# Basis sums of a group in two parts, with half of its x1 sums between them

### What does this kernel compute?

```python
# layer 1: relational convolution with 8 bases
W = jnp.einsum('rb,bio->rio', w_comp, weight)
h = jnp.einsum('ni,rio->rno', x, W)
node_repr = jax.ops.segment_sum(h[etypes, src], dst, num_segments=N_NODES) + h_bias
x1 = _layernorm(x + node_repr)
# layer 2: mean of neighbours
agg = jax.ops.segment_sum(x1[src], dst, num_segments=N_NODES)
out = _layernorm(x1 + x1 @ W_self + b_self + agg / deg[:, None] @ W_neigh)
```

### Which lines change?

The basis sums of a group run as chunks 0 to 3 and chunks 4 to 7, and the x1 sums of chunks 0 to 3 run between the two. The x1 sums of chunks 4 to 7 stay where all eight were, behind the turn of a part. The signal `z_done` stays behind the last basis sum, `rows_read` behind the last x1 sum. The wait for a free PSUM bank that opens the x1 sums moves with their first half. The wait for the group's rows stands ahead of the first half and is for all eight chunks, as before.

```diff
--- before.py
+++ after.py
@@ -2061,27 +2061,39 @@
                                                     wc_blk[:, :, :].rearrange("p c b -> p (c b)"), start=True, stop=True)
                         last.then_inc(w1.wc_ready, 1)
 
-                    def sum_group(g):
-                        after(pe, w1.z_copied, g - 1)
-                        pe.wait_ge(w1.a_ready, g + 1)
-                        rows_arrived(w1, g)
-                        for c in range(real_chunks(g)):
+                    def half_of(g, h):
+                        return range(h * HALF, min((h + 1) * HALF, real_chunks(g)))
+
+                    def sum_half(g, h):
+                        if h == 0:
+                            after(pe, w1.z_copied, g - 1)
+                            pe.wait_ge(w1.a_ready, g + 1)
+                            rows_arrived(w1, g)
+                        for c in half_of(g, h):
                             last = nc.tensor.matmul(zwins[g % 2][:, c // HALF, c % HALF // 2], slot_rows(g, c), a[:, g % 4, c],
                                                     start=(c % 2 == 0), stop=(c % 2 == 1 or c == real_chunks(g) - 1))
-                        last.then_inc(w1.z_done, 1)
-
-                    def early_sums(g):
-
-                        if g % 2 == 0:
-                            bank_free("pair", g // 2)
-                        if g == last_group:
-                            bank_free("single", g)
+                        if h:
+                            last.then_inc(w1.z_done, 1)
+
+                    def early_half(g, h):
+
+                        if h == 0:
+                            if g % 2 == 0:
+                                bank_free("pair", g // 2)
+                            if g == last_group:
+                                bank_free("single", g)
                         if not narrow(g):
-                            for c in range(real_chunks(g)):
+                            for c in half_of(g, h):
                                 last = nc.tensor.matmul(windows_of(g)[:, 0, c // 2],
                                                         wide_rows[:, g % WIDE_SLOTS, c, d:2 * d], oh1[:, g % 6, c],
                                                         start=(c % 2 == 0), stop=(c % 2 == 1 or c == real_chunks(g) - 1))
-                            last.then_inc(rows_read, 1)
+                            if h:
+                                last.then_inc(rows_read, 1)
+
+                    def sum_group(g):
+                        sum_half(g, 0)
+                        early_half(g, 0)
+                        sum_half(g, 1)
 
                     def count_pair(p):
                         pe.wait_ge(counted, p + 1)
@@ -2116,7 +2128,7 @@
                         sum_group(g)
                         if g in turned_at:
                             turn_part(turned_at[g])
-                        early_sums(g)
+                        early_half(g, 1)
                         if g % 2:
                             count_pair(g // 2)
                             project_pair(g // 2)
@@ -2125,10 +2137,10 @@
 
                     sum_group(last_group - 1)
                     turn_part(last_part - 1)
-                    early_sums(last_group - 1)
+                    early_half(last_group - 1, 1)
                     finish_group(last_group - 1)
                     sum_group(last_group)
-                    early_sums(last_group)
+                    early_half(last_group, 1)
                     finish_group(last_group)
                     turn_part(last_part)
```

### What does the profiler show before the change?

The page is one execution under the profiler, slowest core; times in us unless marked ns, Lnnn a source line. Parts: engine busy times, 40 slices in busy tenths (PEclk is TensorE's granted clock), DMA queues, the critical chain, the costliest instruction groups (busy, mean ns, idle before and its releaser), DMA issues.

```text
span 4161.9 us, 35843 instructions
## 1 busy us (share of the span) xinstructions
PE 2097.7 (50%) x12449; PEld 1989.7 (48%) x12449; DVE 1409.9 (34%) x3630; ACT 329.6 (8%) x668; POOL 2416.5 (58%) x2545
## 2 busy tenths in 40 slices
PE   2445545545544565455465555664244444444444
PEld 1444545545544555455465555664244443443434
DVE  5232222212221222122122212221245576566534
ACT  1010000000000000000000000010000000000001
POOL 6654555555456455555456466665666666666662
PEclk9777667666666666666667667675555566666666
DMA  4822332233223232322233233332122222222232
GB/s 120 258 63 74 90 87 86 83 93 87 82 83 98 80 89 85 87 86 85 78 91 100 79 97 99 94 97 57 44 54 54 53 61 55 60 54 61 66 82 55
DMA packets 256497, 343.97 MB, mean 83 GB/s; under 512 B 47280, under 2 KB 189205, under 8 KB 256310
## 3 DMA queue, kind: packets, MB, share of 16 engines
q0 software_dynamic: 104560, 262.44, 22.8%
q1 hardware_dynamic: 151750, 79.19, 6.5%
HBM read 310.42 MB, written 43.86 MB: 85 GB/s over the span
## 4 chain that ended last, share of the span: by engine, by line
another core or an unknown queue 35%; issue 22%; PE 18%; DVE 16%; ACT 2%; POOL 2%; DVEq 1%; DMA 1%; SPq 0%; ACTq 0%; POOLq 0%
PE zps L2069 6%; PE yps L2096 3%; DVE acc L1927 3%; PE yps L2081 2%; PE tps L2096 2%; DVE acc L1844 2%; DVE acc L1729 2%; POOL rows L1496 2%; DVE acc L1931 2%; DVE acc L1819 2%; PE tps L2081 1%; ACT acc L1566 1%; DVE acc L1707 1%; DVE xout L1610 1%
## 5 line engine op out<-in xcount | busy, mean ns | idle before, releaser
L1496 POOL DMA_INDIRECT rows<-x_x_rows,src_t x1469 | 1397.5, 951 | 1139.1 <-DMA deg_rows<-acc 511.2
L2069 PE MATMUL zps<-acc,rows 128*128 128x168 f32 x3322 | 708.5, 374 | 315.2 <-DMA rows<-x_x_rows,src_t 187.2
L1523 POOL DMA_INDIRECT rows<-x_rows,picked_mem x680 | 645.5, 949 | 332.5 <-issue 193.6
L2069 PEld LDWEIGHTS zps<-acc,rows 128*128 128x128 f32 x3322 | 640.2, 241 | 339.5 <-issue 338.9
L1729 DVE TENSOR_TENSOR acc<-acc,yps 128x63 f32 (+1 forms) x563 | 123.3, 219 | 1258.1 <-PE yps L2096 770.0
L2096 PE MATMUL yps<-acc,picked_mem 128*128 128x168 f32 x1120 | 247.1, 391 | 362.8 <-ACT acc L1566 283.3
L2096 PEld LDWEIGHTS yps<-acc,picked_mem 128*128 128x128 f32 x1120 | 229.0, 255 | 373.6 <-ACT acc L1566 292.7
L2081 PEld LDWEIGHTS yps<-oh,rows 128*128 128x128 f32 x1994 | 287.7, 219 | 144.4 <-issue 144.4
L2081 PE MATMUL yps<-oh,rows 128*128 128x21 f32 x1994 | 278.4, 277 | 143.3 <-issue 143.2
L1707 DVE TENSOR_TENSOR acc<-oh,tps 128x1344 f32<-128x1344 f32 x208 | 323.3, 1554 | 77.2 <-remote 49.2
L2190 PE MATMUL zps<-acc,rows 128*128 128x128 f32 x1360 | 280.4, 373 | 110.9 <-issue 110.6
(11 more groups left out here) (294 smaller groups left out, 1933.3 us busy)
## 6 DMA issues: line engine op xcount, KB each, us to landing
rows<-x_x_rows,src_t POOLq DMA_INDIRECT x1469
acc<-in_edge_type_dram SPq DMA_DIRECT2D x207, 64.0 KB
x_x_rows<-in_x_dram SPq DMA_DIRECT2D x20, 576.0 KB
x_x_rows<-zrow SPq DMA_DIRECT2D x20, 576.0 KB
rows<-x_rows,picked_mem POOLq DMA_INDIRECT x680
x_rows<-xout SPq DMA_DIRECT2D x49, 128.0 KB
xin<-in_x_dram SPq DMA_DIRECT2D x48, 128.0 KB
out_dram<-xout SPq DMA_DIRECT2D x24, 256.0 KB
```

Source lines behind the costliest of these rows:

```text
L1496: gather = pool.indirect_dma_start(out=wide_rows[:, g % WIDE_SLOTS, c, :], out_offset=None, in_=table, in_offset=bass.IndirectOffsetOnAxis ...
L1523: pool.indirect_dma_start(out=rows[:, j % SLOTS, c, :], out_offset=None, in_=x1_rows[0:n_nodes, :], in_offset=bass.IndirectOffsetOnAxis(ap ...
L2069: last = nc.tensor.matmul(zwins[g % 2][:, c // HALF, c % HALF // 2], slot_rows(g, c), a[:, g % 4, c], start=(c % 2 == 0), stop=(c % 2 == 1 ...
```

### How fast was the old version?

| | us |
|---|---|
| median of 3 runs | 4209.96 (4186.95 to 4213.45) |
| profiled execution | 4163.57, span 4161.9 |
| TensorE busy, matmul | 2097.7 (50%) |
| VectorE busy | 1409.9 (34%) |
| ScalarE busy | 329.6 (8%) |
| GpSimd busy | 2416.5 (58%) |
| basis sums, line 2069, busy | 708.5 |
| wide gathers, line 1496, busy, and idle before | 1397.5, 1139.1 |

### What happened to the run time?

Slower: a run takes 1.1% more time than it did.

The changed kernel takes 4235.69 us in the median of 16 runs (4219.51 to 4258.90); beside them the kernel before took 4190.59 us in 16 runs. The ratio is 1.0111, with a 95% interval of 1.0083 to 1.0140: about 45 us slower. The profiled execution has a span of 4231.0 us. (Ratios leave out runs more than 1.5% above a kernel's fastest and medians keep them, so the two need not quite agree.)

What follows compares the result with a forecast made beforehand. The prediction took GpSimd's gathers, waiting for a part's store, to bound the kernel. A later turn, +19 us, and filled TensorE idle time, -5 us, summed to +14 us, giving 4220 us, range 4170 to 4270.

Steps and rivals of the forecast that it cites:

- A signal 0.93 us later just fits: At ScalarE's copy of the basis sums: it ends at 1710.58 us, project products begin at 1711.54, so the delay fits.
- The slip of the part's turn, +19 us: On TensorE, a finished part's turn comes 0.93 us later at perhaps half of about 40 parts, adding 19 us.
- The gap ahead of the turn is filled: TensorE's idle time before the turn takes the moved half, saving 0.9 us at a quarter of parts, partly counted: -5 us.
- What bounds the stage: From about 300 to 2800 us GpSimd's gathers set the pace; between 1400 and 1800, 87.6 us waits for a store.
- The strongest way to a slower end: Both the part's turn and the pair's copy slip in every loop: 40 times 1.86 us, 74 us, giving 4284 us.

### Why was the prediction right in direction and too small in size?

The prediction was 4220 us, 4170 to 4270, with no change over 1% as the likeliest case. The measured 4235.69 us lies in the range and on the slower side; the ratio of 1.0111 stands just over the 1% that was given 0.70 to hold, in the outcome that was given 0.18. Its sum was +14 us, against about +45 us measured. That the time still comes near 4220 us is in part luck: the sum started from the 4209.96 us of three runs, while 16 runs put the kernel before at 4190.59 us, and what made the loss was priced at nothing.

The main cause is the lateness of one signal, which stands for about two thirds of the loss. The split puts four chunks' x1 sums ahead of the last basis sum, and so ahead of the signal that lets ScalarE copy a group's basis sums out. With every matmul in its old place and that signal alone moved onto the x1 sums of chunk 3, in odd groups only, the kernel took 1.0080 times its former time (1.0053 to 1.0106); the full change, on the same chip, took 1.0127 times (1.0069 to 1.0185). The intervals overlap, so the share is rough.

Step by step:

- **"A signal 0.93 us later just fits" was the step that failed.** The moved matmuls delay the signal for ScalarE's copy of the basis sums, and this was taken to cost nothing. It was read from one timeline outside a burst, where TensorE does four x1 chunks in 0.93 us, and the copy ended at 1710.58 us for products that began at 1711.54. The copy that counts is that of the odd group whose rows arrive while GpSimd is in a burst, a row of gathers issued 1.25 us apart. There TensorE finishes slowly: in the changed kernel basis sums recorded to end at 619.60 us released their copy at 646.48. The signal then falls behind the burst's end. In unbroken bursts of 32 gathers this befell 10 of 22 copies before and 22 of 28 after. The project products follow the burst instead of running inside it, 4.85 us for 16 recorded matmuls at a granted clock of 0.5, so 1.2 GHz. In one round of each kernel, compared, the next gathers start 21.85 us after the burst and not 16.75.
- **The size is of this kind.** Until 2500 us GpSimd's waits of 19 us or longer became 20 instead of 10, and all waits between bursts sum to 691 us instead of 634. The stage's last gather ends at 2883.5 us instead of 2818.1, 65 us later in these two executions; the spans differ by 69.1 us, the medians by 45.
- **The slip of the part's turn, +19 us, is not the main term.** With all basis sums first and half of the x1 sums still ahead of the turn, the ratio was 1.0024 (0.9996 to 1.0052): about 10 us, perhaps nothing and perhaps the 19, on a chip on which the full change was not timed. With the split in even groups alone, the groups that a turn follows, it was 1.0020 (0.9989 to 1.0051).
- **The gap ahead of the turn is filled, which was priced at -5 us, and no gain is seen.** Idle time before the turn fell from 5.5 to 1.1 us between 1400 and 1800 us, but the products and the store were late by more.
- **What bounds the stage was read rightly**: GpSimd's gathers and the store that they wait for. That wait rose from 511.2 to 669.3 us.
- **The strongest way to a slower end named both places**, turn and copy, but priced each at 0.93 us per loop, in all 40 loops, which gave +74 us. In the traces a round with a late copy waits 4 to 5 us longer (21.0 us on average against 16.6) and the others nothing.

With the split in odd groups alone, where no turn follows, the ratio was 1.0040 (1.0001 to 1.0079). That is slower, but less than the signal's own 1.0080; the intervals overlap, and how the loss divides between the signal and the rest is not settled to better than some 0.3%. Part of the rest may be TensorE's clock: its mean granted share was 0.649 to 0.660 in the runs of the changed kernel and 0.642 to 0.651 with the split in odd groups alone, against 0.653 to 0.671 in the kernel before and 0.662 to 0.669 with the signal alone moved. What the lower clock costs here was not tried apart.

### What carries over to other kernels?

A signal belongs on the last instruction that its waiter needs, and nothing else should slip ahead of it; price such a slip in the stretch where the engine is slowest, not by the mean or by a quiet stretch. In a loop across engines look at which rounds are long and which short, since a small delay may change their number. Check a recorded matmul end against the start of whoever waits for it before taking it as time.

### What did the runs show of the hardware?

TensorE can advance slowly while GpSimd issues a burst of indirect gathers. In the kernel before, a group's basis sums stood 0.7 us or a multiple of it apart in one such burst, from 1488.1 us on, where outside bursts the 16 recorded matmuls take 2.4 to 4.9 us together. From its timeline of TensorE:

```profile
1489.70 2.48 PE L2096 MATMUL tps<-acc,picked_mem 128*128 128x168 f32 x16
...
1497.26 0.18 PE L2081 MATMUL yps<-oh,rows 128*128 128x21 f32 x1 [0.54 <-issue]
1497.96 0.39 PE L2081 MATMUL yps<-oh,rows 128*128 128x21 f32 x2 [0.53 <-issue]
...
1503.63 0.44 PE L2069 MATMUL zps<-acc,rows 128*128 128x168 f32 x1 [0.71 <-issue]
1505.03 0.44 PE L2069 MATMUL zps<-acc,rows 128*128 128x168 f32 x1 [0.96 <-issue]
1505.73 0.44 PE L2069 MATMUL zps<-acc,rows 128*128 128x168 f32 x1 [0.26 <-issue]
1507.83 0.44 PE L2069 MATMUL zps<-acc,rows 128*128 128x168 f32 x1 [1.66 <-issue]
1508.53 0.44 PE L2069 MATMUL zps<-acc,rows 128*128 128x168 f32 x1 [0.26 <-issue]
```

That group's 16 recorded matmuls run from 1499.70 to 1520.17 us. The burst's first 9 us are not slow: 16 project products at 1489.70 us took 2.48 us, and VectorE used them at 1492.39. VectorE is not slowed: its product for the one-hot windows takes 1553 to 1556 ns in all 208 cases. The granted clock was 0.50 in the slow stretch, but the clock alone is not the reason: the first spaced matmuls, at 1497.26 and 1497.96 us, fall in a stretch (1497.0 to 1498.2 us) at 1.00, and at 0.50, outside a burst (1483.17 us), 16 recorded matmuls of this line took 4.83 us.

The Trainium skill, page "SBUF — State Buffer", section "Who interferes with whom", says that DMA never contends with a compute engine, since each side has ports of its own. The trace neither proves nor refutes that for SBUF's ports, but it shows that within such bursts something holds TensorE up. What it is (instructions, operands or the way of its signals) was not tried, and stays open.
